# A graph network with a residual norm: the wait ahead of the third support listens to the third product from the end of the dense stage

### What is the reference?

```python
def _gcn_layer(x, adj, W, b):
    support = jnp.einsum('bnf,fh->bnh', x, W)
    return jnp.einsum('bnm,bmh->bnh', adj, support) + b
h = jax.nn.relu(_gcn_layer(x, adj, W1, b1))
h = jax.nn.relu(_gcn_layer(h, adj, W2, b2))
out = _layernorm(x + _gcn_layer(h, adj, W3, b3), axis=-1)
```

### Which lines change?

The semaphore `near_end` is raised by the first of the three passes, the third matmul from the end of the stage, where the second raised it.

```diff
             def three_passes(acc, st_hi, st_lo, mv_hi, mv_lo, start, stop, near_end=None):
 
-                nc.tensor.matmul(acc, st_hi, mv_hi, start=start, stop=False)
-                mm = nc.tensor.matmul(acc, st_hi, mv_lo, start=False, stop=False)
+                mm = nc.tensor.matmul(acc, st_hi, mv_hi, start=start, stop=False)
                 if near_end is not None:
                     mm.then_inc(near_end, 1)
+                nc.tensor.matmul(acc, st_hi, mv_lo, start=False, stop=False)
                 return nc.tensor.matmul(acc, st_lo, mv_hi, start=False, stop=stop)
```

### What does the profiler show before the change?

How to read it: one execution, slowest core, us unless ns; L and a number is a source line. 1 busy time by engine, 2 the same in 40 slices (tenths; PEclk the granted TensorE clock), 3 DMA queues, 4 the chain that set the end, 5 groups by cost and what they waited for, 6 DMA issues and landing times.

```text
span 412.2 us, 6884 instructions
## 1 busy us (share of the span) xinstructions
PE 404.0 (98%) x2535; PEld 359.4 (87%) x2535; DVE 311.3 (76%) x649; ACT 181.5 (44%) x301; POOL 102.2 (25%) x77
## 2 busy tenths in 40 slices
PE   8999999999999999999999999999999999999994
PEld 5788989898898988989898898989989898898984
DVE  2765887969788796978969788795978869787545
ACT  2646264362624517173362725527163461725343
POOL 2221212323023232212323022232302323124012
PEclk9999999999999999999999999999999999999998
DMA  7994054170623618053270714517053260201003
GB/s 233 206 178 72 2 140 65 53 153 27 144 36 109 96 51 153 1 148 56 67 138 27 161 18 121 84 51 150 29 123 59 95 110 30 72 2 51 2 2 103
DMA packets 137352, 35.24 MB, mean 85 GB/s; under 512 B 117104, under 2 KB 136816, under 8 KB 137328
## 3 DMA queue, kind: packets, MB, share of 16 engines
q1 hardware_dynamic: 137184, 34.74, 38.7%
q10 hardware_dynamic: 144, 0.13, 0.1%
HBM read 26.48 MB, written 8.39 MB: 85 GB/s over the span
## 4 chain that ended last, share of the span: by engine, by line
PE 96%; DVE 2%; DMA 1%; issue 0%; SPq 0%; POOL 0%; DVEq 0%
PE acc_b L320 11%; PE acc_b L324 11%; PE acc_b L321 11%; PE acc_c L320 10%; PE acc_c L321 10%; PE acc_c L324 10%; PE acc_a L320 5%; PE acc_a L355 5%; PE acc_a L354 5%; PE acc_a L358 5%; PE acc_a L324 5%; PE acc_a L321 5%; DMA adj_raw<-in_adj 1%; DVE stats L701 0%; PE turned L344 0%; DVE y L699 0%
## 5 line engine op out<-in xcount | busy, mean ns | idle before, releaser
L263 POOL TENSOR_TENSOR x_lo<-x_rows,x_hi 128x1024 fp32r<-128x1024 f32 x15 | 36.1, 2409 | 156.2 <-DVE x_hi L661 156.2
L320 PE MATMUL acc_c<-s_hi,adjT_hi 128*128 128x256 f32 x248 | 68.7, 277 | 0.3 <-DVE s_lo L634 0.3
L321 PE MATMUL acc_c<-s_lo,adjT_hi 128*128 128x256 f32 x248 | 68.5, 276 | 0.0
L324 PE MATMUL acc_c<-s_hi,adjT_lo 128*128 128x256 f32 x248 | 68.5, 276 | 0.0
L520 ACT ACTIVATE axT_hi<-acc_a 128x512 fp32r<-128x512 f32 x32 | 19.2, 599 | 104.9 <-PE acc_a L324 103.6
L513 ACT ACTIVATE adjT_hi<-turned 128x512 fp32r<-128x512 f32 x62 | 36.8, 600 | 53.9 <-DVE turned L617 49.4
L278 POOL TENSOR_TENSOR rstd<-var_eps,minus_half 128x2 f32<-128x2 f32 x30 | 22.3, 743 | 135.0 <-DVE var_eps L689 135.0
L715 DVE TENSOR_SCALAR y<-y,mean,rstd 128x256 f32<-128x256 f32 x56 | 50.3, 939 | 4.1 <-POOL rstd L278 3.3
L321 PE MATMUL acc_b<-adjT_lo,s_hi 128*128 128x512 f32 x128 | 49.8, 389 | 0.0
L320 PE MATMUL acc_b<-adjT_hi,s_hi 128*128 128x512 f32 x128 | 49.8, 389 | 0.0
L324 PE MATMUL acc_b<-adjT_hi,s_lo 128*128 128x512 f32 x128 | 49.8, 389 | 0.0
(11 more groups left out here) (90 smaller groups left out, 976.8 us busy)
## 6 DMA issues: line engine op xcount, KB each, us to landing
adj_raw<-in_adj SPq DMA_DIRECT2D x60, 256.0 KB, 4.8
out_y<-y SPq DMA_DIRECT2D x31, 256.0 KB, 2.2
x_rows<-in_x SPq DMA_DIRECT2D x15, 512.0 KB, 3.6
adj_raw<-in_adj SPq DMA_DIRECT2D x1, 1024.0 KB, 8.1
w_raw<-in_W SPq DMA_DIRECT2D x3, 256.0 KB, 5.7
x_rows<-in_x SPq DMA_DIRECT2D x4, 128.0 KB, 4.2
b_rows<-in_b SPq DMA_DIRECT2D x1, 512.0 KB, 11.2
out_y<-y ACTq DMA_DIRECT2D x1, 128.0 KB, 2.7
```

The source lines that it names most:

```text
L263: nc.gpsimd.tensor_tensor(x_lo[:], x_rows[s][:], x_hi[:].bitcast(F32), ALU.subtract).then_inc(x_lo_ready, 1)
L320: nc.tensor.matmul(acc, st_hi, mv_hi, start=start, stop=False)
L321: mm = nc.tensor.matmul(acc, st_hi, mv_lo, start=False, stop=False)
L324: return nc.tensor.matmul(acc, st_lo, mv_hi, start=False, stop=stop)
```

### How fast was the old version?

| | |
|---|---|
| time, median of 3 runs | 412.76 us (412.48 to 414.68) |
| the profiled execution, its own time | 414.0 us |
| its span | 412.2 us |
| TensorE matmuls busy | 404.0 us (98%) |
| TensorE weight loads busy | 359.4 us (87%) |
| VectorE / ScalarE / GpSimd busy | 311.3 / 181.5 / 102.2 us |
| chain that ended last | TensorE 96%, VectorE 2%, DMA 1% |
| granted clock of TensorE, 0 to 400 us | 1.00 |
| granted clock of TensorE, 400 to 412 us | 0.89 |

### What was predicted before the run?

The prediction took TensorE to bound the kernel. Closing 15 seams (1.5 us) and a sixteenth was to gain 1.6 us: 412.76 - 1.6 = 411.2 us, in a range of 410.3 to 412.9.

### What happened to the run time?

New time over old: 1.0135, so slower.

The kernel became slower. After the change it takes 418.65 us (417.21 to 419.40, 4 runs), before 412.69 us (412.48 to 414.68, 4 runs): ratio 1.0135, 95% interval 1.0113 to 1.0157.

A forecast was written before the change was run, and what follows sets the result against it.

The forecast's parts named there:

- Where the kernel is bound: Whole kernel: TensorE bounds it, busy 404.0 of 412.2 us, and the chain of waits is 96% TensorE.
- the old wait costs a seam: Ahead of support3: the wait delays its first weight load from 159.18 to 159.40 us, costing matmuls 0.10 us a graph.
- the signal from the third product: End of the dense stage: a signal one product earlier starts the support's weight load at 159.17 us, closing the seam.
- The 1.5 us for the 15 seams: Support's first pass, 288 ns against 276 ns in the second: 12 ns x 128 = 1.5 us in all.
- the sixteenth seam: Output stage near the end, using the same signal: including it raises the total gain to 1.6 us.
- the whole sum: Whole kernel: closing the seams is all that changes, 412.76 - 1.6 = 411.2 us.
- the 276 ns of the later passes: Support: mean of the second pass, against which the first pass's 288 ns was counted as 12 ns extra.
- the data was ready and nothing behind is starved: Support behind the dense stage: no wait for its data is listed, so starting 0.1 us sooner does no harm.
- The way named for a slower end: Kernel body: without pauses the granted clock averages 0.99, adding about 4 us, 415.2 us; slower by over 0.5%: 0.06.

The follow-up runs named there:

- the long pause in the middle: The kernel before, with a wait on the last product of support3 added between support3 and support2: 422.87 us (ratio 1.0264).

### Why was the prediction wrong?

The main cause: in this kernel a row of pairs of a weight load and a 256-column matmul ran at one of two paces, 113.3 or 117.8 ns. Behind the pause of the old wait all 15 stretches (the 96 such matmuls of support3, support2 and output behind a dense stage; 72 in the last) ran at the quick one. With the change there is no pause, and all 15 run at the slow one. With the wait left out altogether, and nothing else changed, the kernel took 418.05 us and showed the same 118 ns; the changed kernel took 418.65 us. Why the pace follows the pause here is open.

- Where the kernel is bound: right. TensorE set the time on both sides, and VectorE's busy time did not move (311.3 and 311.4 us).
- That the old wait costs a seam, an extra 0.1 us ahead of the support's second matmul, and that the signal from the third product lets the next weights load under the last dense product, and closes the seam: right. The load started at 160.66 us with the last product at 160.65, and the first two matmuls of the support started 0.12 us apart instead of 0.22. The 1.5 us for the 15 seams is the right size too: in the kernel before, a seam costs 2.82 - 2.72 = 0.10 us. At the sixteenth seam, ahead of an output near the end, the pace was 118 ns on both sides, and there the forecast gain of 0.10 us came in full (2.92 us before, 2.83 after).
- That this is the whole sum, 412.76 - 1.6 = 411.2 us: wrong, and this is the step that failed. It took the 276 ns of the later passes for a constant of the matmul and counted only the first pass, so the slower pace without the pause stood at nothing in the sum. It measured 0.0045 us on each of 95 steps, 0.43 us a stretch, against 0.10 us that the seam cost. Net 0.33 us a graph, 4.8 us in all.
- That the data was ready and nothing behind is starved by a start 0.1 us sooner: true as a statement on data, and it missed the pace, which is in no list of waits. TensorE was as busy at 118 ns as at 113.
- The way named for a slower end, that the pauses keep something in balance, the granted clock above all (415.2 us, chance of any slower end 0.06): something does hang on the pauses, but the clock was not it. It was 1.00 in the slow stretch (160.88 to 172.18 us) and in the quick one.

What picks the pace is open. Entered from a dense stage without a pause, support3 was slow in 60 of 60 cases (the changed kernel, the one without the wait, and two with a pause added further on). The pause of the kernel before, behind the second product from the end, gave the quick pace 15 of 15 times in its profile, and again 15 of 15 with a later pause added; but the same kind of pause between hidden2 and an output near the end was followed by the slow pace in that same profile. A pause 0.23 us longer, on the last product, gave it 15 of 15 in one execution and 13 of 15 in another, and all ten executions with it took 415.8 to 422.67 us. A pause in the middle of the stretch, between support3 and support2, gave the slow one 15 of 15 times in two kernels and 13 of 15 in the one whose support3 was quick. Nor does a pace need a pause to change: the last support3 of the kernel, entered at 118 ns with no pause ahead of it, runs at 113 ns in all eight profiles. As the same pause in the same execution gives either, the program alone does not decide, and a matter of a few ns may decide: with the wait on the last product the first matmul came 445 or 446 ns after the last dense one in the 28 stretches at 113 ns and 447 ns in the two at 118 ns. With the long pause in the middle, 334 ns stood ahead of quick and slow stages alike. So this is argued, not shown.

The Trainium skill, on the page "TensorE: Matmul & The Clock Gate", section "Back-to-back issue gap", says that in a stream of weight loads and matmuls both set the spacing, and gives 262 cycles at 2.4 GHz for an isolated matmul of 256 columns, an estimate of 109 ns. The trace agrees that the pair is slower than that, 113.3 ns at best, and it has the pair at 117.8 ns as well, at the same granted clock.

### What carries over to other kernels?

A pause on a bottleneck engine is not only its own length: compare the distance between starts of the work behind it, before it is taken away. A wait of an engine on its own semaphore that no data needs may buy more than it costs; take it out completely in one run and see what it was worth (here 5 us, for 0.10 us a graph). Nor is it a tool to be set by reasoning: with the signal one product earlier or later, the median was 4 to 9 us longer than before.

### What did the runs show of the hardware?

- Pairs of a 128x128 weight load and a 256-column matmul ran 113.3 or 117.8 ns apart, at granted clock 1.00, and in the stretches behind the dense stages they kept the pace over up to 96 of them, over two changes of bank and operands. It was not always so: from the output to the last support3 it changed from 118 to 113 ns with no pause between.
- The pace can differ from graph to graph in one execution behind the same pause: 11.41 and 10.98 us for the same 96 matmuls.
- With the wait on the last product of the dense stage six executions spread from 415.99 to 422.67 us, where the kernel before had 412.56 to 414.44 beside it.
- The stages of 512 columns had one steady distance, 0.227 us, in both kernels, at granted clock 1.00.
